# An eight-head graph attention layer: half of its score tiles turned on TensorE in fp32, features kept transposed

## What was changed

The tiles of a unit part into two kinds. Tiles 0 to 3 go on as before: fp16 high and low parts, turned by DMA, 16 fp16 products; three of the four high copies move from ScalarE to GpSimd. Tiles 4 to 7 stay fp32: TensorE turns them (`turn`), ScalarE and VectorE copy them out of PSUM, and eight fp32 products follow, 64 output features each, written in turn to either column half of the array. Scores and g are fp32 products over 64 rows: the first 512 columns from partitions 0 to 63, the others from partitions 64 to 127. The sums are spread by one fp32 product of ones with diagonals made on GpSimd. The features of the head's output stay transposed in H2T, so that the products with W_out are two of 512 columns; `l1_rows` turns H2T back once, after the loop. x^T is stored to DRAM by `l1_prepare` and loaded batch by batch into both partition halves.

```diff
@@ l1_prepare
-    psX = [m.ps(f"psX{i}", [P, N], F16) for i in range(2)]
+    psX = [m.ps(f"psX{i}", [P, N]) for i in range(2)]
...
+            @block.sync
+            def _(sp):
+                for p in range(B // 2):
+                    sp.wait_ge(S["x_act"], p + 1)
+                    sp.wait_ge(S["x_dve"], p + 1)
+                    sp.dma_start(st["xT_rows"][cols(p), :], XTp[:, p, :]).then_inc(stored[p], 16)
...
@@ l1_heads: buffers
-        EH = [m.sb(f"EH{k}", [P, NT, HALF], F16) for k in range(2)]
-        EL = [m.sb(f"EL{k}", [P, NT, HALF], F16) for k in range(2)]
+        EH = m.sb("EH", [P, NT, HALF], F16)
+        EL = m.sb("EL", [P, NT, HALF], F16)
+        ET = m.sb("ET", [P, NT, HALF])
...
         psS = [m.ps(f"psS{i}", [P, N]) for i in range(2)]
+        psE = [m.ps(f"psE{i}", [P, HALF]) for i in range(2)]
         psA = m.ps("psAtt", [P, HALF])
         psY = m.ps("psY", [P, HALF])
-        psR = m.ps("psR", [P, HALF])
-        psG = m.ps("psG", [P, HALF])
-        psG16 = psG[:, :].bitcast(F16)
+        psR = [psA, psE[0]]
+        psO = [psA, psE[1]]
...
@@ l1_heads: TensorE
+                def g_product(b, k):
+                    u = HEADS * b + k
+                    pe.wait_ge(xt[k // 4], 32 * b + 32)
+                    reach(pe, S["r_copied"], 2 * u - 2)
+                    reach(pe, S["o_scaled"], 2 * u - 3)
+                    for hf, ps in enumerate((psE[0], psA)):
+                        last = pe.matmul(ps[:, :], MW[cols(hf, D), k, :], XT[k // 4][cols(hf, D), cols(hf, HALF)],
+                                         start=True, stop=True)
+                    last.then_inc(S["g_ps"], 1)
...
-                    for xt, start in ((XT1, True), (XT2, False)):
-                        for hf in range(2):
-                            last = pe.matmul(psS[t % 2][:, cols(hf, HALF)], GT[q][:, cols(t)], xt[:, b, cols(hf, HALF)],
-                                             start=start, stop=not start)
+                    for hf in range(2):
+                        last = pe.matmul(psS[t % 2][:, cols(hf, HALF)], GT[k % 2][cols(hf, D), cols(t)],
+                                         XT[k // 4][cols(hf, D), cols(hf, HALF)], start=True, stop=True)
...
+                def turn(u, t):
+                    n = 4 * u + t - 4
+                    pe.wait_ge(S["exps"], NT * u + t + 1)
+                    for j in range(2):
+                        if t > 4:
+                            pe.wait_ge(S[f"ev{j}"], n)
+                        elif j:
+                            reach(pe, S["o_scaled"], 2 * u)
+                        elif there(u + 1):
+                            pe.wait_ge(S["g0"], u + 2)
+                        else:
+                            pe.wait_ge(S["r_copied"], 2 * u)
+                        for jj in range(4):
+                            last = pe.transpose(psE[j][:, cols(jj)], Z[:, t % RING, cols(4 * j + jj)], ident[:, :])
+                        last.then_inc(S["turned"], 1)
...
+                def attend(b, u, first):
+                    if first == 0:
+                        for j in range(2):
+                            pe.wait_ge(S[f"ev{j}"], 4 * u + 4)
+                        pe.wait_ge(S["xs"], b + 1)
+                    for j in range(first, first + 4):
+                        last = pe.matmul(psE[1][cols(j % 2, D), :], Xs[:, j, :], ET[:, j, :],
+                                         start=(j < 2), stop=(j >= NT - 2))
+                    if first:
+                        last.then_inc(S["o_ps"], 1)
...
-                    for t in range(4):
-                        for k in range(2):
-                            last = pe.matmul(psR[:, cols(t)], r16[:, k, t:t + 1].broadcast_to([P, P]),
-                                             c["ident16"][:, :], start=(k == 0), stop=(k == 1))
-                    last.then_inc(S["r_ps"], 1)
+                    pe.matmul(psR[half][:, :], ones[:, :], DG[:, :, :].rearrange("p t n -> p (t n)"),
+                              start=True, stop=True).then_inc(S["r_ps"], 1)
...
-                    for t in range(4):
-                        pe.matmul(psY[:, cols(t, D)], OT[:, cols(t)], TW[q][:, WLIN:WLIN + D], start=True, stop=False)
-                        last = pe.matmul(psY[:, cols(t, D)], yr[:, cols(t)], TW[q][:, WOUT:WOUT + D],
-                                         start=False, stop=True)
-                    last.then_inc(S["h2_ps"], 1)
+                    pe.matmul(psY[0:D, :], tab[:, k, WLIN:WLIN + D], OT[half][:, :], start=True, stop=True)
+                    pe.matmul(psY[D:P, :], tab[:, k, WOUT:WOUT + D], yr[:, :], start=True, stop=True)\
+                        .then_inc(S["h2_ps"], 1)
...
+                    for t in range(NT):
+                        new = ahead(b, k, t)
                         if new:
                             scores(*new)
+                        if there(u) and 3 <= t < 7:
+                            turn(u, t + 1)
+                        if t == 0 and there(u - 1):
+                            attend_split(b1, u - 1, 12, 16)
+                            spread_sums(u - 1, 1)
+                            attend(b1, u - 1, 0)
+                        if t == 1 and there(u - 1):
+                            attend(b1, u - 1, 4)
+                        if t == 1 and there(u - 2):
+                            times_wout(2 * u - 3, k2, 1)
+                        if t == 2 and there(u + 1):
+                            g_product(*shifted(b, k, 1))
+                        if t == 3 and there(u - 1):
+                            times_w(2 * u - 2, k1, 0)
+                        if t == 4 and there(u):
+                            spread_sums(u, 0)
+                        if t == 5 and there(u - 1):
+                            times_wout(2 * u - 2, k1, 0)
+                        if t == 6 and there(u):
+                            attend_split(b, u, 0, 4)
+                        if t == 7 and there(u):
+                            attend_split(b, u, 4, 12)
+                        if t == 7 and there(u - 1):
+                            times_w(2 * u - 1, k1, 1)
@@ l1_heads: GpSimd
+                def unit(b, k):
+                    u = HEADS * b + k
+                    high(u, 0)
+                    if there(u - 1):
+                        diagonal(2 * u - 1, 1)
+                    low(u, 0)
+                    high(u, 1)
+                    low(u, 1)
+                    if k == 0:
+                        features(b)
+                    high(u, 2)
+                    diagonal(2 * u, 0)
+                    low(u, 2)
+                    low(u, 3)
@@ l1_heads: VectorE, the mask's wait
-                    dve.wait_ge(S["scores"], g + 1)
-                    if not early:
-                        dve.wait_ge(S["lo"], g - 3)
+                    dve.wait_ge(S["scores"], NT * u + t + 1)
+                    if t < 4:
+                        reach(dve, S["turned"], 8 * (u - 1) + 2 * t + 2)
+                    else:
+                        dve.wait_ge(S["lo"], 4 * u + t - 3)
...
@@ layer1
+        H2 = m.sb("H2", [P, NT, B, D])
+        l1_rows(nc, c, H2T, H2)
         l1_output(nc, c, X, H2, w["l1"]["bout"])
```

More of the change, by code:

```diff
@@ L1063, in _ @@
             @block.gpsimd
             def _(pool):
[L1065 to L1070, removed]
+                pool.memset(ones[:, :], 1.0).then_inc(S["ones"], 1)
@@ L1072, in _ @@
+                pool.memset(lin[:, :], 0.0).then_inc(S["zero"], 1)
+                pool.wait_ge(S["zero"], 1)
             @block.tensor
             def _(pe):
[L1074 to L1078, removed]
+                for p in range(B // 2):
+                    if p >= 2:
+                        pe.wait_ge(S["x_act"], p - 1)
+                        pe.wait_ge(S["x_dve"], p - 1)
+                    for t in range(NT):
+                        last = pe.transpose(psX[p % 2][:, cols(t)],
+                                            X[:, t, 2 * p:2 * p + 2, :].rearrange("p b f -> p (b f)"), c["ident"][:, :])
+                    last.then_inc(S["x_ps"], 1)
+                    if p == 1:
+                        for h in range(HEADS):
+                            wh = WhT[:, h, :, :].rearrange("p k f -> p (k f)")
+                            last = pe.matmul(psM[:, h, :], wh, wh, start=True, stop=True)
+                        last.then_inc(S["m_ps"], 1)
@@ L1082, in _ @@
                 for h in range(HEADS):
-                    last = pe.matmul(psC[:, :], bb[:, h, :], tab[:, h, WOUT:WOUT + D],
+                    last = pe.matmul(psC[:, :], tab[:, h, WOUT:WOUT + D], bh[:, h:h + 1].broadcast_to([P, 2]),
                                      start=(h == 0), stop=(h == HEADS - 1))
                 last.then_inc(S["w_ps"], 1)
[L1086 to L1093, removed]
@@ L1141, in l1_heads, with there @@
+        xt = [m.sem(f"l1_xt{k}") for k in range(2)]
         hi_turned = [m.sem(f"l1_hi_turned{r}") for r in range(RING)]
```

(281 more changed lines are left out.)

404 lines of the change are left out of this document (149 added, 255 removed).

## What the kernel has to compute

```python
def gat_layer(x, graph, W, b):
    h = x @ W                                              # (8, 1024, 128) for one head
    s = jnp.einsum('bnd,bmd->bnm', h, h) * graph
    s = jnp.where(s == 0.0, NEG_INF, s)
    a = jax.nn.softmax(s, axis=2)
    return jnp.einsum('bnm,bmd->bnd', a, h) + b

heads = jax.vmap(lambda W, b: gat_layer(flow_x, graph, W, b))(Wh, bh)     # 8 heads
cat = jnp.moveaxis(heads, 0, 2).reshape(B, N, H * D)
x = jax.nn.leaky_relu(cat, negative_slope=0.01)
out = gat_layer(x, graph, W_out, b_out)                    # starts with x @ W_out
return jax.nn.leaky_relu(out, negative_slope=0.01)
```

## Where the time went without the edit

| | |
|---|---|
| time, median of 3 runs (lowest to highest) | 3545.0 us (3544.9 to 3546.26) |
| the profiled execution: its time, its span | 3544.89 us, 3543.1 us |
| TensorE matmul, busy | 2926.4 us, 83% of the span |
| VectorE, ScalarE, GpSimd, busy | 2493.4, 2372.7 and 1970.4 us |
| DMA queue of the transposes and loads, share of 16 engines | 57.4% |
| EH<-Hn and EL<-Ln, DMA transposes | 512 each |
| TensorE's clock in the slices of the loop over the units | 9 tenths or more |

### Its profile

The page is one execution under the profiler, slowest core; times in us unless marked ns, Lnnn a source line. Parts: engine busy times, 40 slices in busy tenths (PEclk is TensorE's granted clock), DMA queues, the critical chain, the costliest instruction groups (busy, mean ns, idle before and its releaser), DMA issues. The chain is left out here.

```text
span 3543.1 us, 57594 instructions
## 1 busy us (share of the span) xinstructions
PE 2926.4 (83%) x14872; PEld 1511.5 (43%) x14872; DVE 2493.4 (70%) x4145; ACT 2372.7 (67%) x2979; POOL 1970.4 (56%) x1040
## 2 busy tenths in 40 slices
PE   8884666666685799999999999999987869994995
PEld 5561111111143455555555555555544534442553
DVE  1346999999726688888888888888868971015566
ACT  1235888888723888888888888888866750002675
POOL 0005999999701677777777777777750010002565
PEclk9666999999855899999999999999999989996998
DMA  3104778777601899999999999999980010000000
GB/s 119 33 19 119 209 208 210 207 208 209 177 0 15 143 181 183 183 183 183 183 183 184 183 183 183 183 183 183 183 146 1 0 50 0 0 0 16 7 3 25
DMA packets 1141564, 431.18 MB, mean 122 GB/s; under 512 B 1104192, under 2 KB 1105280, under 8 KB 1140864
## 3 DMA queue, kind: packets, MB, share of 16 engines
q1 hardware_dynamic: 1141504, 430.44, 57.4%
HBM read 155.54 MB, written 4.19 MB: 45 GB/s over the span
## 5 line engine op out<-in xcount | busy, mean ns | idle before, releaser
L1192 POOL TENSOR_TENSOR Ln<-Z,Hn 128x1024 f16<-128x1024 f32 x512 | 1093.3, 2135 | 351.4 <-ACT Hn L1352 348.0
L1401 DVE CUSTOM_DVE_ANT_0 Z<-psS,neg 128x1024 f32<-128x1024 f32 x512 | 625.2, 1221 | 170.6 <-PE psS L1237 144.9
L1342 ACT ACTIVATE Z<-Z,nb,TS 128x1024 f32<-128x1024 f32 x512 | 630.7, 1232 | 130.1 <-DVE nb L1411 129.0
L713 POOL TENSOR_TENSOR X<-elu,cc 128x1024 f32<-128x1024 f32 x256 | 610.2, 2437 | 40.3 <-DVE elu L775 17.8
L1352 ACT ACTIVATE Hn<-Z 128x1024 f16<-128x1024 f32 x512 | 541.2, 1057 | 53.3 <-ACT Z L1342 39.3
L1237 PE MATMUL psS<-XT,GT 128*128 (+1 forms) x2048 | 528.6, 381 | 4.2 <-DVE mx L1401 1.5
L1253 PE MATMUL psAtt<-EH,XP 128*128 128x512 f16 x1024 | 391.4, 382 | 64.9 <-DMA EL<-Ln 62.3
L1254 PE MATMUL psAtt<-EL,XP 128*128 128x512 f16 x1024 | 390.6, 381 | 0.0
L730 PE MATMUL psB<-BS,SEL 128*128 (+1 forms) x512 | 162.5, 401 | 235.4 <-DVE v L767 217.6
L796 ACT ACTIVATE elu<-v,aggP 128x1024 f32<-128x1024 f32 x256 | 294.1, 1149 | 90.0 <-DVE v L767 83.7
L767 DVE SCALAR_TENSOR_TENSOR v<-hT,aggP,psB 128x1024 f32<-128x1024 f32 x256 | 325.5, 1272 | 25.4 <-PE psB L730 25.2
(11 more groups left out here) (298 smaller groups left out, 5150.3 us busy)
## 6 DMA issues: line engine op xcount, KB each, us to landing
cc<-coef_rows SPq DMA_DIRECT2D x512, 256.0 KB, 4.1
adjT<-in_adjT SPq DMA_DIRECT2D x2, 4096.0 KB, 20.2
EH<-Hn SPq DMA_TRANSPOSE x512, 3.3
EL<-Ln SPq DMA_TRANSPOSE x512, 3.3
adjn<-in_adj SPq DMA_DIRECT2D x8, 512.0 KB, 3.7
xTi<-in_xT SPq DMA_DIRECT2D x4, 512.0 KB, 8.1
xT_batch<-in_xT SPq DMA_DIRECT2D x8, 256.0 KB, 3.6
coef_rows<-cT SPq DMA_DIRECT2D x8, 256.0 KB, 2.9
```

The lines of the kernel that those rows point to most:

```text
L713: pool.tensor_tensor(out=y[:, k, :], in0=el[:, k, :], in1=cc[:, k, :], op=ALU.mult)\
L1192: pool.tensor_tensor(out=Ln[:, r, :], in0=Z[:, r, :], in1=Hn[:, r, :], op=ALU.subtract)\
L1342: act.activation(Z[:, r, :], Z[:, r, :], ACT.Exp, bias=nb[:, r:r + 1], scale=TS[q][:, 0:1], accum_out=rs[q][:, t:t + 1]).then_inc(S["exps" ...
L1401: dve.tensor_tensor_reduce(out=Z[:, r, :], in0=psS[t % 2][:, :], in1=neg[:, t, :], scale=1.0, scalar=LOWEST, op0=ALU.add, op1=ALU.max, acc ...
```

## Forecast, written ahead of the run

TensorE was taken to bound the head-unit loop, together with the transposes before the change: about 24 us of streaming plus some 2 us of waits make 26 us a unit, +215 us in all, so 3760 us, between 3600 and 3990.

## Measured

The edit cost 9.8% of the run time.

The changed kernel takes 3891.91 us (median of 4 runs, 3891.35 to 3897.15) against 3544.95 us before on the same chip: 1.0983 times as long, 95% interval 1.0964 to 1.1002, or 347 us more.

The account below looks back on a forecast made before the run.

Parts of the forecast that it names:

- The forecast's main point: Loop over 64 head units: TensorE has almost no slack, so added work makes the kernel slower, chance 0.89.
- The turning: TensorE in a unit: four tiles turned, eight 128x128 fp32 transposes each, 3.5 us.
- the fp32 attention in column halves: TensorE in a unit: eight fp32 attention products, 1.08 us a pair with its tail, 3.5 us.
- the scores in two row halves overlap: Scores in the loop: row halves overlap as column halves do; if not, 7 us a unit more, past 4100 us.
- a score tile stay at 0.87 us: Scores in the loop: time per tile unchanged at 0.87 us if the two row halves overlap.
- about 24: TensorE's streaming in a unit: the sum goes from about 21 to about 24 us.
- the waits, put at 2 us: TensorE in a unit: waits around shared PSUM banks and between unlike products, some 2 us.
- 64 x 3.4: Step from a unit to the kernel: 26 us a unit makes 64 x 3.4 = +215 us.
- preparation and turning back cancel within 10 us: Outside the loop: changes in preparation and the new turning back of the features cancel within 10 us.
- The way to a faster kernel: Loop: fp32 products over 64 rows cost half, other engines set about 21 us a unit, 3430 us; faster had chance 0.09.

## Review

### Why the forecast held, and what was off in it

The main cause: TensorE ends last in the loop, and the change lengthens its own work in each of the 64 units, from 21.3 to 26.0 us. With the program order changed so that it has next to no waits, the same work still took 3748.1 us, 203 us above the kernel before, with TensorE busy for 797.3 of 800 us. The other 144 of the 347 us are waits that the changed order of work brings, 2.1 us in most units and more at the start of a batch: they went when the short copies on ScalarE and two operations on VectorE were put ahead of the next tile's exponential and mask, and the turning one tile later.

TensorE's time in a unit, from each product's start to the next one's, without waits (before; then the changed work in the order that has no waits; rounded):

| | before, us | after, us |
|---|---|---|
| scores, 8 tiles | 8 x 0.87 = 7.0 | 8.3 |
| turning, 4 tiles | - | 3.8 |
| attention products | 4 x 1.73 = 6.9 | fp16 3.55, fp32 3.65 |
| output features (W_out) | 2 x 1.73 = 3.5 | 2.0 |
| sums spread | 1.1 | 1.9 |
| product with W | 1.9 | 2.0 |
| g | 0.9 | 0.9 |
| sum | 21.3 | 26.0 |

- The forecast's main point was that TensorE has almost no slack, so that turning half of the tiles on it costs more than the halved attention products give back, whatever DMA, ScalarE and GpSimd gain. That is what the table shows: 16 fp16 products fewer are paid for by 8 fp32 ones, and the turning comes on top. Before the change TensorE waited 36.6 us in 800 us, 1 us a unit, most of it for DMA transposes (1700 to 2500 us: total, times, longest):

```profile
PE psAtt L1253 <- DMA EL<-Ln: 27.7, 52, 1.4
```

These waits, 0.8 us a unit, are what the halved transposes could give back to TensorE, though the share of the DMA engines in the loop fell from 0.96 to 0.43.
- The turning was put at 3.5 us a unit and measured 3.8; the fp32 attention in column halves at 3.5 and measured 3.65. Both were read from other stages of the kernel before, and that worked.
- That the scores in two row halves overlap was right. With both halves of the columns in one row half a tile took 1.91 us instead of 1.06, and the kernel 4246.1 us. But the forecast let a score tile stay at 0.87 us, and that term was mis-sized, the largest miss in the sum: eight tiles take 8.3 us, not 7.0. Each change of the array's division lengthens an fp32 product beside it by about 0.1 us: in the order without waits, such products of 512 columns (score tiles, g, the product with W) take 0.86 us with no change beside them, 0.95 to 0.96 us with one and 1.06 us with one on either side. Scores over the whole array with zeros in the lower rows, the same columns with fewer changes of division, took 1.71 to 1.82 us a tile where a whole-array product follows, against 1.91 us with one row half, and the kernel 95 us less; about 1.0 us a unit of that is the changes, 0.4 us a shorter wait for the copy of g. The Trainium skill says, in "TensorEngine Tiling (Array Packing)", Tiling Modes, that changing the tiling mode drains the TensorE, and not merely going from one tile to another; the trace agrees that a change of mode costs time, with these 0.86, 0.96 and 1.06 us; that it is a drain, no run here shows.
- So TensorE's work came to 26.0 us where the forecast had about 24; the waits, put at 2 us, measured 2.1, and the unit 28.1 where 26 was forecast. With the 64 units that is most of the 132 us by which 3760 us was too low. (The forecast's step from a unit to the kernel, 64 x 3.4, should have been 64 x 3.3 = 211 us, from 22.7 to 26.) That 3760 us lies so near to the 3748 us of the order without waits is luck: the forecast's 26 us a unit were 24 of work and 2 of waits, the measured 26.0 are all work.
- The forecast laid the waits to shared PSUM banks and to changes between unlike products. The bank shared by g and the turning is one of them, but the larger reason is the order on ScalarE: a short copy behind a fresh tile's exponential. Turning one tile later by itself did not help (3926.6 us against 3891.9), since the wait went on to the next product.
- That preparation and turning back cancel within 10 us was nearly right: -15 and +29 us, 14 us in sum.
- The way to a faster kernel, in which the other engines allow about 21 us a unit, was not reached in any run: with TensorE's transposes left out, a unit still took 27.1 us in the changed order, with 4.6 us of TensorE's waits, most of them for ScalarE, and 24.3 us in the better one, with 1.8 us of waits, most of them for VectorE. Whether some other order would let the other engines pass a unit in 21 us stays open.

### What to carry to other kernels

Before work is moved from a DMA queue to an engine, look whether that engine idles in the very stage: here TensorE had 1 us of waits in a unit of 22.7, and of the 4.7 us by which its work grew 3.3 us went to the end even in the best order tried. When an engine is nearly full, list what its next instruction waits for, and see where that stands in the other engine's program: a copy of 0.6 us behind an exponential cost TensorE up to 1.6 us, and moving the short operations forward, with the turning a tile later, gave back 144 us without touching the work. And an experiment that leaves work out tells the price of that work only if no second chain lies just below: the transposes' 3.8 us a unit showed as 1.1 us (62 us in 56 units) in one order and as 1.75 us (98 us in 56 units) in the other.

### What was not expected of the hardware

- Changing the division of the array for the scores costs about 1.0 us a unit, though the columns streamed are the same: the kernel with all scores in one row half took 4246.1 us, with zeros in the other rows and the whole array 4150.9 us, and 0.4 of the 1.3 us between their units is a shorter wait.
- The turning back of the features runs at half the clock. The windows of the changed kernel around it:

```profile
2900.00:2955.00 55.00, 49.70 (x217) 19.89 (x216) 29.24 (x58) 29.09 (x49) 26.90 (x19) 0.97 0.41 77
2955.00:2970.00 15.00, 11.68 (x42) 3.60 (x40) 3.00 (x5) 1.97 (x3) 0.00 (x0) 0.89 0.00 0
2970.00:2977.00 7.00, 4.02 (x6) 0.80 (x6) 0.92 (x2) 0.69 (x1) 0.00 (x0) 0.50 0.00 0
2977.00:3005.00 28.00, 27.57 (x128) 27.38 (x128) 2.46 (x4) 2.39 (x4) 0.00 (x0) 0.50 0.00 1
```

The granted clock, the third number from the end of a line, falls between 2966 and 2967 us (0.88 in that microsecond, 0.50 in the next) to the level of 1.2 GHz. Just before, TensorE ran the last units' few products with waits of 1.6 and 0.8 us. It stays there for the 28 us in which TensorE is busy without a gap (in all seven traces with this step the middle product of the 128 takes 421 ns), and an fp32 weight load of 128x128 takes 333 ns where it takes 190 ns for the product with W in the loop.
- GpSimd turns 128x1024 from fp32 to fp16 in 1.04 us, ScalarE in 1.05 us, while GpSimd's difference of two such tiles takes 2.13 us.
